# A one-column tile moved behind the other small tables, in a fused attention and FFN kernel

## The edit

The allocation of eps moves from in front of x1 to behind lid. No instruction is changed. The tiles x1, x1_hi, x1_lo, xa, xa_hi, xa_lo, h2_hi, h2_lo, silu, beats, inner, wins, x1_held, carry, idle, cidx, aidx, lscale and lid begin 4 bytes lower than before; lmask and what follows stay where they were.

```diff
         kcs = sb("kcs", [P, KH, NT])
         guess = expo
-        eps = sb("eps", [P, 1])
         x1 = sb("x1", [P, KH, NT])
         x1_hi, x1_lo = (sb(f"x1_{s}", [P, KH, NT], F32R) for s in ("hi", "lo"))
         xa = sb("xa", [P, NT])
@@
         lscale = sb("lscale", [P, 1])
         lid = sb("lid", [P, 1])
+        eps = sb("eps", [P, 1])
         lmask = sb("lmask", [P, B])
```

## What the kernel has to compute

```python
x = x + attn(cond(x, idx, weights), W_qkv, W_out)   # cond: einsum('bct,bcd->bdt', x, weights[idx])
x = x + ffn(cond2(x, W, A, Bm, scalings, idx2), w_gate, w_up, w_down)

# attn: q, k = phi(.), phi = elu + 1; cumulative sums along L
out = q * cumsum(k * v) / (q * cumsum(k) + 1e-9);  out @ W_out.T * 16 ** -0.5
# cond2: x @ W.T plus a low-rank adapter of rank 16, chosen per batch entry
# ffn: h = silu(x @ w_gate) * (x @ w_up); of every 4 neighbours in h the 2 largest
#      by size stay, the others become 0; h_sparse @ w_down
```

## Where the time went without the edit

| what | value |
|---|---|
| time, median of 3 runs (lowest to highest) | 454.79 us (454.15 to 455.66) |
| span of the profiled execution | 454.7 us |
| TensorE matmuls, busy | 441.4 us, 97%, 1961 matmuls |
| TensorE weight loads, busy | 348.9 us, 77% |
| VectorE busy | 414.2 us, 91% |
| ScalarE busy | 255.0 us, 56% |
| share of TensorE in the chain that ended last | 88% (VectorE 8%) |
| mean granted TensorE clock | 0.992 of full speed |

### Profiler output for the unedited kernel

How to read it: one execution, slowest core, us unless ns; L and a number is a source line. 1 busy time by engine, 2 the same in 40 slices (tenths; PEclk the granted TensorE clock), 3 DMA queues, 4 the chain that set the end, 5 groups by cost and what they waited for, 6 DMA issues and landing times.

```text
span 454.7 us, 6095 instructions
## 1 busy us (share of the span) xinstructions
PE 441.4 (97%) x1961; PEld 348.9 (77%) x1963; DVE 414.2 (91%) x614; ACT 255.0 (56%) x382; POOL 6.6 (1%) x13
## 2 busy tenths in 40 slices
PE   6997999999999999999999999999999999999996
PEld 2745877788788787887878887887878887888875
DVE  2598699999999999999999899999999999998986
ACT  2456796546834746548645648349465468245331
POOL 5000000000000000000000000000000000000000
PEclk9898999999999999999999999999999999999999
DMA  5861100000310004000130004000130002000101
GB/s 142 292 225 46 53 2 0 1 0 1 96 48 1 0 0 144 0 0 0 49 95 0 0 0 144 0 0 0 45 99 0 0 0 92 0 1 0 46 2 46
DMA packets 16076, 19.02 MB, mean 42 GB/s; under 512 B 5265, under 2 KB 10961, under 8 KB 16065
## 3 DMA queue, kind: packets, MB, share of 16 engines
q1 hardware_dynamic: 15088, 17.44, 11.6%
q10 hardware_dynamic: 704, 0.85, 0.7%
q0 software_dynamic: 272, 0.59, 0.4%
HBM read 14.23 MB, written 4.65 MB: 42 GB/s over the span
## 4 chain that ended last, share of the span: by engine, by line
PE 88%; DVE 8%; issue 1%; DMA 1%; POOL 1%; ACT 1%; DVEq 0%
PE front_ps L319 10%; PE front_ps L320 9%; PE front_ps L321 9%; PE gate_ps L319 7%; PE gate_ps L321 7%; PE gate_ps L320 7%; PE up_ps L320 6%; PE up_ps L321 6%; PE up_ps L319 6%; PE down_ps L319 6%; PE down_ps L321 6%; PE down_ps L320 6%; PE front_ps L342 4%; POOL first_cond L299 1%; DVE hid L937 1%
## 5 line engine op out<-in xcount | busy, mean ns | idle before, releaser
L621 ACT ACTIVATE silu<-gate_ps 128x512 f32<-128x512 f32 x64 | 38.1, 596 | 28.3 <-PE gate_ps L321 27.4
L319 PE MATMUL gate_ps<-h_lo,gate_hi 128*128 128x512 f32 x128 | 51.9, 405 | 0.0
L321 PE MATMUL gate_ps<-h_hi,gate_hi 128*128 128x512 f32 x128 | 50.6, 395 | 0.0
L319 PE MATMUL up_ps<-h_lo,up_hi 128*128 128x512 f32 x128 | 50.6, 395 | 0.0
L321 PE MATMUL up_ps<-h_hi,up_hi 128*128 128x512 f32 x128 | 50.6, 395 | 0.0
L320 PE MATMUL up_ps<-h_hi,up_lo 128*128 128x512 f32 x128 | 50.6, 395 | 0.0
L320 PE MATMUL gate_ps<-h_hi,gate_lo 128*128 128x512 f32 x128 | 50.4, 394 | 0.0
L886 DVE TENSOR_TENSOR hid<-silu,up_ps 128x512 f32<-128x512 f32 x64 | 43.5, 680 | 6.9 <-PE up_ps L321 4.3
L319 PE MATMUL down_ps<-sparse_lo,wd_hi 128*128 128x512 f32 (+1 forms) x128 | 49.3, 385 | 0.0
L634 ACT CAST sparse_hi<-hid 128x1024 fp32r<-128x1024 f32 (+1 forms) x34 | 33.3, 1000 | 28.4 <-DVE hid L937 28.2
L321 PE MATMUL down_ps<-sparse_hi,wd_hi 128*128 128x512 f32 (+1 forms) x128 | 49.0, 383 | 0.0
(11 more groups left out here) (162 smaller groups left out, 937.7 us busy)
## 6 DMA issues: line engine op xcount, KB each, us to landing
xrow<-in_x_rows SPq DMA_DIRECT2D x8, 512.0 KB
xcol<-in_x_cols SPq DMA_DIRECT2D x8, 512.0 KB, 3.7
out_y<-y SPq DMA_DIRECT2D x7, 512.0 KB, 2.8
hid<-in_w_gate SPq DMA_DIRECT2D x1, 1024.0 KB, 4.9
hid<-in_w_up SPq DMA_DIRECT2D x1, 1024.0 KB, 7.1
mag<-in_w_qkv ACTq DMA_DIRECT2D x1, 768.0 KB, 5.0
mag<-in_w_down SPq DMA_DIRECT2D x1, 512.0 KB, 7.8
y<-in_w_down SPq DMA_DIRECT2D x1, 512.0 KB, 10.0
```

The costliest lines, as they stand in the source:

```text
L319: nc.tensor.matmul(ps, w_hi, v_lo, start=start and n == 0, stop=False)
L321: last = nc.tensor.matmul(ps, w_hi, v_hi, start=False, stop=stop and n == len(terms) - 1)
L621: nc.scalar.activation(silu[:, b % 2], gate_ps[b % 2][:], ACT.Silu).then_inc(silu_made, 1)
```

## Expected

TensorE was taken to bound the kernel where the change acts. 454.8 - 4.8 for quicker matmuls + 0.3 for waits gives 450.3 us, range 448.9 to 452.2.

## Measured

The edit saved 0.67% of the run time.

The changed kernel takes 451.71 us (451.03 to 452.39, 5 runs) beside 454.79 us (454.15 to 456.03, 5 runs): ratio 0.9933, 95% interval 0.9911 to 0.9955, so 2.0 to 4.0 us less. The spans of the two profiled executions differ by more, 454.7 and 449.8 us. 1.5 of these 4.9 us lie ahead of the first regular step of the loop (94.13 and 92.61 us from the start), where the granted clock of the first 40 us was 0.91 in the one and 0.96 in the other; that part isn't all owed to the change.

A forecast was written before the change was run, and what follows sets the result against it.

The forecast's parts named there:

- That streams of displaced tiles pay: TensorE matmuls into the same PSUM tile: 395 ns streaming x1 or h2, against 391 for xc and 389 for sparse.
- 4 to 6 ns: Extra time claimed for each TensorE matmul that streams a displaced tile; 3.8 and 5.8 us at the two ends.
- At 5 ns that is 4.8 us: Gate, up, wa, la and lb matmuls: 120 per tile of rows, 960 in the kernel, each 5 ns quicker.
- Some tenths may be given back as waits: TensorE would wait for VectorE, losing some tenths of the gain; 0.3 us added back for the kernel.
- way to a slower kernel: Loop: TensorE 1% quicker waits some 0.4 us per step for VectorE, 5 ns stay; about 457 us, slower 0.02.
- slack of 4%: Steady state: VectorE busy 38.66 and 38.32 of 40 us, so about 4% free, while TensorE is busy throughout.
- Down by four bytes: Tiles from x1 to aidx, and lscale and lid, were said to move four bytes lower.
- a multiple of 64 bytes: Streamed x1, xa and h2 would now begin at such addresses, as xc and sparse did; misplacement costs 4 to 6 ns.
- The rival named in the prediction: The 5 ns belong to the tiles' place in the partition or neighbouring writes; time stays 454.8 us; within 0.3% 0.11.
- VectorE's operations last the same: VectorE operations take equal time on displaced tiles (689 ns for x1's low part) and others (685).

## Review

### Why the prediction was right in its direction and range, and where it was not

The prediction was 450.3 us, in a range of 448.9 to 452.2, with 0.87 for faster; measured are 451.71 us and a ratio of 0.9933 (0.9911 to 0.9955). Direction and source of the gain were right. The size came out near because two terms of the sum, both too small, have opposite signs: that part was luck.

**The main cause.** In the kernel before, x1, xa and h2, which matmuls stream, began 32 bytes off the place that the weights have modulo 1024 (called displaced in what follows); the change brought them to the same place. With that, the matmuls on h2 start 226.7 ns apart in place of 233.6. It is the distance between the streamed tile and the weights that does it: with x1, xa and h2 left at their old addresses and the weights, xc and sparse moved by the same 32 bytes, the kernel took 451.78 us, and with all streamed tiles at multiples of 128 bytes but 96 bytes off the weights' place it took 456.58, slower than before.

**That streams of displaced tiles pay, read from the page before.** The prediction compared the durations of matmuls that stream different tiles, and found 395 ns for x1 and h2 beside 389 to 391 for xc and sparse. That was right: after the change those four groups have 389, and with only h2 left displaced, h2 stayed at 395 and x1 had 388. The 391 of xc was itself too long, as these matmuls run behind slow ones; so the low end of the prediction's 4 to 6 ns had no ground.

**"At 5 ns that is 4.8 us."** This term was too small. The duration of one matmul isn't the pace; from start to start the difference is 6 to 7 ns. The 96 matmuls a step outside the stretch with waits gave 567 ns, and the 24 inside it 170. Another 97 ns a step came from the 48 matmuls on xc, which the prediction had left out: a tile that isn't displaced is slow for six or seven matmuls after a displaced one. With 15 ns elsewhere that is 0.85 us in each step of the loop (one tile of 512 rows), where 120 matmuls at 5 ns make 0.60; the loop's six steps alone gain 5.1 us in this way.

**"Some tenths may be given back as waits."** This term was mis-sized by more. It was put at 0.3 us for the whole kernel and is 0.40 us in every step of the loop, 2.4 us in its six steps. And the waits are not for VectorE, as the prediction had it, but for ScalarE: TensorE waits for silu of block 2 and of block 3, of the eight blocks of the hidden layer, where it waited only for the latter, as ScalarE comes to silu behind a table load of 1.28 us. The prediction had such a loss, some 0.4 us in each of the six steps, in its way to a slower kernel, and there only together with matmuls that don't get quicker; the loss came, and the matmuls got quicker all the same. With ScalarE's order changed so that both silu end earlier, these waits went away, but TensorE then waited 0.60 us for VectorE's low part of x1, and the step fell only from 51.68 to 51.61 us; VectorE had itself waited 0.33 us for ScalarE some 6 us before, so whether another order keeps more stays open. VectorE is busy for 38.6 of 40 us, and the slack of 4% in the sum did not keep it out of TensorE's way. So of the 0.85 us that the matmuls gain in a step, 0.45 are kept, 2.7 us in the loop, out of 3.1 for the whole kernel.

**"Down by four bytes", and a multiple of 64 bytes.** Both steps were wrong in the mechanism, without harm to the number. Tiles lie at multiples of 32 bytes, so the displacement was 32. And the multiple of 64 isn't the rule: with x1, xa and h2 at multiples of 64 but 64 bytes off the weights' place the kernel took 452.79 us with 230.3 ns from start to start on h2, and 128 bytes off 454.21 us with 232.6. The rival named in the prediction, that the place in the partition counts, was nearer to this, but it would have had the change do nothing, and the change happened to set the distance to zero.

**VectorE's operations last the same.** Right: with silu and the other elementwise tiles behind h2 left 32 bytes off the kernel took 450.93 us, as quick as with them in place.

### What to carry to other kernels

Where TensorE loads new weights for every matmul and streams 512 float32r columns, look at the distance from start to start of matmuls that differ only in the tile they stream. If one group is a few per cent slower, compare the addresses of streamed tiles and weights in the compiled program: here equal places modulo 512 gave the full pace, and 32, 64, 96 and 128 bytes apart cost 1 to 3.5%. A small table belongs behind the big tiles. One that must stand between them could be padded so that the next big tile is at the place of the weights again, which no run here tried with a full 512 bytes. A quicker TensorE then gives part of it back to the next engine in line, here 0.40 of 0.85 us a step.

### What the runs showed of the hardware that was not expected

- Streamed tile and weights act on each other by their distance: 226.7 ns from start to start at 0 bytes, 233.2 to 233.6 at 32, 228.9 to 230.3 at 64, 233.3 to 234.6 at 96, 232.5 to 232.6 at 128 (tiles on h2 and x1). The slices of weights that single matmuls load start at steps of 512 bytes, and in the kernel after those 512 bytes off went at 226.7 ns like the others, so 512 is as good as 0. Whether 256 bytes are wasn't tried, nor other types than float32r. For 64 eps stood right in front of x1 in both runs, so a part of eps in that was not separated; at 96 the pace on h2 was 234.6 ns with eps there and 233.3 with it elsewhere.
- The Trainium skill (TensorE: Matmul & The Clock Gate, Step-by-step: what each phase is for) says that the weights have a read port of their own: "Loading the next tile's weights doesn't steal SBUF read bandwidth from the running matmul." The runs set a limit to it: with the weights moved by 32 bytes and the streams by 128, the matmuls of 512 columns became 3% slower, 226.7 to 233.3 ns, and the same move of both by 32 bytes cost nothing. That loads and streams meet in the memory behind the ports would fit, but is only argued.
- The slow pace outlasts its cause: six or seven matmuls on a well-placed tile, behind matmuls on a displaced one, have 224 to 241 ns before they settle at 227. Why wasn't tried.
